# Two-layer graph and FFN kernel: the closing of attention groups moved and its quotient placed on GpSimd, the L1 graph layer projecting ahead of its gather, counts handed on through ScalarE

**Trace summary.** The page is one execution under the profiler, slowest core; times in us unless marked ns, Lnnn a source line. Parts: engine busy times, 40 slices in busy tenths (PEclk is TensorE's granted clock), DMA queues, the critical chain, the costliest instruction groups (busy, mean ns, idle before and its releaser), DMA issues. The chain is left out here.

```text
span 2310.5 us, 42910 instructions
## 1 busy us (share of the span) xinstructions
PE 1786.8 (77%) x13881; PEld 1133.5 (49%) x13881; DVE 1529.8 (66%) x3189; ACT 1228.1 (53%) x2333; POOL 463.7 (20%) x421
## 2 busy tenths in 40 slices
PE   4578873488888449724659999999999997399997
PEld 4345552367777118512434555555555556155554
DVE  5546656277777782674777766767776754677886
ACT  3498872156565010113555888888888882244332
POOL 0000000500000320000003555555555560000000
PEclk7699995599999869856888999999999997599999
DMA  8030000555654110010783112001001000000001
GB/s 327 5 105 1 0 1 1 178 188 195 219 191 142 54 36 1 5 34 6 146 166 90 33 48 75 15 26 38 18 22 38 1 2 1 0 1 0 0 0 37
DMA packets 110640, 141.22 MB, mean 61 GB/s; under 512 B 31080, under 2 KB 95664, under 8 KB 106928
## 3 DMA queue, kind: packets, MB, share of 16 engines
q1 hardware_dynamic: 104496, 114.35, 16.4%
q10 hardware_dynamic: 2944, 16.84, 2.7%
q0 software_dynamic: 3072, 8.39, 1.1%
HBM read 104.24 MB, written 35.19 MB: 60 GB/s over the span
## 5 line engine op out<-in xcount | busy, mean ns | idle before, releaser
L1700 POOL TENSOR_TENSOR att_p_lo<-att_prob,att_p_hi 128x512 f16<-128x512 f32 x342 | 394.6, 1155 | 684.4 <-ACT att_p_hi L1684 676.3
L1719 DVE TENSOR_REDUCE att_part<-att_probe 128x1 f32<-128x512 f32 x494 | 341.2, 691 | 185.1 <-PE att_probe L1615 185.1
L1683 ACT ACTIVATE att_prob<-att_score 128x512 f32<-128x512 f32 x342 | 204.4, 598 | 105.7 <-PE att_score L1607 72.2
L1633 PE MATMUL att_out<-a1m_v,att_p_hi 128*128 128x129 f16 x2048 | 246.3, 220 | 0.7 <-POOL att_p_lo L1700 0.6
L1635 PE MATMUL att_out<-a1m_v,att_p_lo 128*128 128x65 f16 x2048 | 231.1, 192 | 0.0
L1605 PE MATMUL att_score<-a1m_qk 97*128 97x512 f16 x512 | 195.6, 382 | 22.2 <-DVE att_p_lo L1750 20.6
L1635 PEld LDWEIGHTS att_out<-a1m_v,att_p_lo 128*128 128x128 f16 x2048 | 183.8, 98 | 56.6
L1615 PE MATMUL att_probe<-a1m_qk 96*128 96x512 f16 x494 | 188.8, 382 | 27.1 <-DVE att_part L1719 26.8
L1684 ACT ACTIVATE att_p_hi<-att_score 128x512 f16<-128x512 f32 x342 | 202.9, 593 | 0.0
L1606 PE MATMUL att_score<-a1m_qk 96*128 96x512 f16 x512 | 194.9, 381 | 0.0
L1607 PE MATMUL att_score<-a1m_qk 96*128 96x512 f16 x512 | 193.6, 378 | 0.0
(11 more groups left out here) (470 smaller groups left out, 4587.3 us busy)
## 6 DMA issues: line engine op xcount, KB each, us to landing
e_raw<-in_L_ffn_W SPq DMA_DIRECT2D x46, 1024.0 KB, 5.9
adj_raw<-in_adj SPq DMA_DIRECT2D x16, 1024.0 KB, 6.6
a1m_qk<-qk_dram ACTq DMA_DIRECT2D x16, 768.0 KB, 8.0
h_slots<-cos_zeros SPq DMA_DIRECT2D x23, 256.0 KB, 3.3
e_rows<-h_slots SPq DMA_DIRECT2D x23, 256.0 KB, 5.1
y_slots<-e_y SPq DMA_DIRECT2D x23, 256.0 KB, 2.2
v_dram<-a1h_V SPq DMA_DIRECT2D x32, 130.0 KB, 6.1
a1m_v<-v_dram ACTq DMA_DIRECT2D x8, 520.0 KB, 9.0
```

Source lines behind the costliest of these rows:

```text
L1633: pe.matmul(out[b][:, q, 0:2 * UP + 1], lhsT=p_hi[m % NB][:, qq], rhs=v[h % 2][:, c, 0:2 * UP + 1], start=c == 0 and q % 2 == 0, stop=Fals ...
L1683: act.activation(prob[i % PB][:, :], bank[:, :], ACT.Exp).then_inc(prob_done, 1)
L1700: pool.tensor_tensor(p_lo[m % NB][:, :], prob[i % PB][:, :], p_hi[m % NB][:, :], ALU.subtract).then_inc(pool_low, 1)
L1719: dve.tensor_reduce(part[r // T % 2][:, r % T // G, r % G:r % G + 1], bank[:, :], AXF, ALU.max).then_inc(reduced, 1)
```

**Old kernel.**

| what | value |
|---|---|
| time, median of 3 (lowest, highest) | 2309.65 us (2308.03, 2310.61) |
| profiled execution: own time, span | 2312.27 us, 2310.5 us |
| PE busy | 1786.8 us (77%) |
| DVE busy | 1529.8 us (66%) |
| ACT busy | 1228.1 us (53%) |
| POOL busy | 463.7 us (20%) |

**Reference program.**

```python
def _L1_gnn_ref(X, A, W_nb, b_nb, W_line, b_line, neibor_num):   # neibor_num = 64
    Ab = A > 0
    keep = Ab & (jnp.cumsum(Ab.astype(jnp.int32), axis=1) <= neibor_num)
    cnt = keep.sum(axis=1, keepdims=True).astype(X.dtype)
    nb_mean = (keep.astype(X.dtype) @ X) / jnp.maximum(cnt, 1.0)
    xj = jax.nn.leaky_relu(nb_mean @ W_nb.T + b_nb)
    xi = jax.nn.leaky_relu(X @ W_line.T + b_line)
    return xi + jnp.where(cnt > 0, xj, jnp.zeros((), X.dtype))

# attention of the L1 FFN block: 8 heads, q and k of 96, v of 64
attn = jax.nn.softmax(jnp.einsum('bhqd,bhkd->bhqk', q, k) * scale, axis=-1)
o = jnp.einsum('bhqk,bhkd->bhqd', attn, v)
...
x = x + _L1_gnn_ref(_layernorm(x, axis=-1), adj, W_nb, b_nb, W_line, b_line, 64)
x = x + _L1_ffn_ref(_layernorm(x, axis=-1)[None], ...)[0]
```

**Modification.** The counts: the running sum and its product with ones are gone; ScalarE copies each count bank to float16, and the next chunk adds the last row of that copy by a matrix that picks it. Loops are written out. The gather: the projection of all tiles comes first, both weights side by side; the projected rows are split into high and low parts and gathered, then divided, biased, bent and added; the means and their turn are gone, and so are the token-major parts of the normalized `x`. Attention: VectorE's closing of a group is at tile 9 instead of 7 and stops at the sum; GpSimd makes the quotient ahead of tile 11's low part.

```diff
@@ -1146,19 +1146,17 @@
                    tile_expert, h_slots, y_slots)
-def keep_first_neighbors(nc, adjT, diag, upper, ones16, x, y_slots, slots, weights):
+def keep_first_neighbors(nc, adjT, diag, upper, last_row, x, y_slots, slots, weights):
     YB = 2 * L0_K
     with ExitStack() as ctx:
         s = Scope(nc, ctx, "keep_")
...
+        carry = [s.sb(f"carry{g}", [P, GN], F16) for g in range(G)]
         fetched = [s.sb(f"fetched{i}", [P, D]) for i in range(YB)]
         fetch_done, added = [s.sem(f"fetch{i}") for i in range(YB)], s.sem("added")
         count = [s.ps(f"count{i}", [P, GN]) for i in range(8)]
...
+        restored, counted, carried, kept = (s.sem(n) for n in ("restored", "counted", "carried", "kept"))
         block = ctx.enter_context(nc.Block())
         @block.gpsimd
@@ -1172,146 +1170,135 @@
         @block.tensor
         def _(pe):
...
+            for c in range(T):
+                pe.wait_ge(restored, c + 1)
                 for g in range(G):
                     n = G * c + g
...
+                    if n >= 8:
                         pe.wait_ge(kept, n - 7)
                     gg = slice(g * GN, (g + 1) * GN)
...
-                    pe.matmul(count[b][:, :], lhsT=ones16[:, :], rhs=before[p % 2][:, gg], start=False, stop=True).then_inc(counted, 1)
-            each(pe, T, 4, chunk)
+                    own = pe.matmul(count[n % 8][:, :], lhsT=upper[:, :], rhs=adjT[:, c, gg], start=True, stop=c == 0)
+                    if c:
+                        pe.wait_ge(carried, n - G + 1)
+                        own = pe.matmul(count[n % 8][:, :], lhsT=last_row[:, :], rhs=carry[g][:, :], start=False, stop=True)
+                    own.then_inc(counted, 1)
+        @block.scalar
+        def _(act):
+            for n in range(G * T):
+                act.wait_ge(counted, n + 1)
+                act.activation(carry[n % G][:, :], count[n % 8][:, :], ACT.Copy).then_inc(carried, 1)
         @block.vector
         def _(dve):
...
-                dve.tensor_tensor(before[1 - p % 2][:, :].unsqueeze(1), before[p % 2][:, :].unsqueeze(1), adjT[:, ds(c, 1), :],
-                                  ALU.add).then_inc(summed, 1)
...
+            for c in range(T):
+                dve.tensor_copy(adjT[:, c, c * P:(c + 1) * P], diag[:, c, :]).then_inc(restored, 1)
+            for c in range(T):
                 for g in range(G):
...
+                    n, gg = G * c + g, slice(g * GN, (g + 1) * GN)
+                    dve.wait_ge(carried, n + 1)
+                    dve.scalar_tensor_tensor(adjT[:, c, gg], count[n % 8][:, :], float(NEIGHBORS), adjT[:, c, gg],
+                                             ALU.is_le, ALU.mult).then_inc(kept, 1)
                 for k in range(L0_K):
...
+                    n = L0_K * c + k
+                    dve.wait_ge(fetch_done[n % YB], 16 * (n // YB + 1))
                     if k:
...
-def neighbor_mean(nc, keep, xn_hi, xn_lo, mean, has):
+                        dve.wait_ge(added, n)
+                    dve.scalar_tensor_tensor(x[:, c, :], fetched[n % YB][:, :], weights[:, k, c:c + 1], x[:, c, :],
+                                             ALU.mult, ALU.add).then_inc(added, 1)
+def project_and_gather(nc, a, x, xnT, W_both, keep, y_hi, y_lo):
     NB = 4
     with ExitStack() as ctx:
...
+        s = Scope(nc, ctx, "go_")
+        b_line, b_nb = s.sb("b_line", [P, D]), s.sb("b_nb", [P, D])
+        val = [s.sb(f"val{i}", [P, D]) for i in range(NB)]
+        leaky = [s.sb(f"leaky{i}", [P, D]) for i in range(NB)]
+        inv, cnt, has = ([s.sb(f"{n}{i}", [P, 1]) for i in range(NB)] for n in ("inv", "cnt", "has"))
+        prod = [s.ps(f"prod{i}", [P, 2 * D]) for i in range(NB)]
         total = [s.ps(f"total{i}", [P, 512]) for i in range(NB)]
...
+        loaded, made, hi_done, lo_done, summed = (s.sem(n) for n in ("loaded", "made", "hi", "lo", "summed"))
+        biased, bent, added, counted, inverted = (s.sem(n) for n in ("biased", "bent", "added", "counted", "inverted"))
         block = ctx.enter_context(nc.Block())
+        @block.sync
+        def _(sp):
+            for b, src in zip((b_line, b_nb), (a["L1_gnn_b_line"], a["L1_gnn_b_nb"])):
+                sp.dma_start(b[:, :], src.unsqueeze(0).to_broadcast([P, D])).then_inc(loaded, 16)
         @block.tensor
         def _(pe):
...
+            def project(t, p):
                 if past(t, NB):
...
+                    pe.wait_ge(lo_done, t - NB + 1)
+                for k in range(KD):
+                    last = matmul3(pe, prod[p][:, :], xnT[0][:, k, ds(t * P, P)], xnT[1][:, k, ds(t * P, P)],
+                                   W_both[0][:, k, :], W_both[1][:, k, :], k == 0, k == KD - 1)
+                last.then_inc(made, 1)
+            def gather(t, p):
+                if past(t, NB):
+                    pe.wait_ge(biased, T + t - NB + 1)
                 for c in range(T):
...
+                    if not past(t, 1):
+                        pe.wait_ge(lo_done, c + 1)
+                    pe.matmul(total[p][:, 0:D + 1], lhsT=keep[:, c, ds(t * P, P)], rhs=y_hi[:, c, 0:D + 1], start=c == 0, stop=False)
+                    last = pe.matmul(total[p][:, 0:D], lhsT=keep[:, c, ds(t * P, P)], rhs=y_lo[:, c, :], start=False, stop=c == T - 1)
                 last.then_inc(summed, 1)
...
+            each(pe, T, NB, project)
+            each(pe, T, NB, gather)
+        @block.scalar
+        def _(act):
+            def split(t, p):
+                act.wait_ge(made, t + 1)
+                act.activation(y_hi[:, ds(t, 1), 0:D], prod[p][:, D:2 * D].unsqueeze(1), ACT.Copy, scale=UNWS).then_inc(hi_done, 1)
+            each(act, T, NB, split)
         @block.vector
         def _(dve):
...
+            dve.memset(y_hi[:, :, D:D + 1], 1.0)
+            dve.wait_ge(loaded, 32)
+            def bend_and_add(u, t, p, weight):
+                dve.wait_ge(biased, u + 1)
+                dve.scalar_tensor_tensor(leaky[p][:, :], val[p][:, :], 0.01, val[p][:, :], ALU.mult, ALU.max).then_inc(bent, 1)
+                xt = x[:, ds(t, 1), :]
+                dve.wait_ge(bent, u + 1)
+                if weight is None:
+                    dve.tensor_tensor(xt, leaky[p][:, :].unsqueeze(1), xt, ALU.add).then_inc(added, 1)
+                else:
+                    dve.scalar_tensor_tensor(xt, leaky[p][:, :].unsqueeze(1), weight, xt, ALU.mult, ALU.add).then_inc(added, 1)
+            def line(t, p):
+                dve.wait_ge(hi_done, t + 1)
+                dve.scalar_tensor_tensor(val[p][:, :], prod[p][:, 0:D], UNWS, b_line[:, :], ALU.mult, ALU.add).then_inc(biased, 1)
+                dve.scalar_tensor_tensor(y_lo[:, ds(t, 1), :], prod[p][:, D:2 * D].unsqueeze(1), UNWS, y_hi[:, ds(t, 1), 0:D],
+                                         ALU.mult, ALU.subtract).then_inc(lo_done, 1)
+                bend_and_add(t, t, p, None)
+            def neighbors(t, p):
                 dve.wait_ge(summed, t + 1)
...
+                dve.tensor_scalar(has[p][:, :], total[p][:, D:D + 1], 0.0, None, ALU.is_gt)
                 dve.tensor_scalar(cnt[p][:, :], total[p][:, D:D + 1], 1.0, None, ALU.max).then_inc(counted, 1)
                 dve.wait_ge(counted, t + 1)
                 dve.reciprocal(inv[p][:, :], cnt[p][:, :]).then_inc(inverted, 1)
                 dve.wait_ge(inverted, t + 1)
...
-def gnn_outputs(nc, a, x, xnT, meanT, W_line, W_nb, has):
...
-def make_triangle(nc, upper, ones16):
+                if not past(t, 1):
+                    dve.wait_ge(added, T)
+                dve.scalar_tensor_tensor(val[p][:, :], total[p][:, 0:D], inv[p][:, :], b_nb[:, :], ALU.mult,
+                                         ALU.add).then_inc(biased, 1)
+                bend_and_add(T + t, t, p, has[p][:, :])
+            each(dve, T, NB, line)
+            each(dve, T, NB, neighbors)
+def make_triangle(nc, upper, last_row):
     with ExitStack() as ctx:
         s = Scope(nc, ctx, "tri_")
@@ -1320,9 +1307,11 @@
         @block.gpsimd
         def _(pool):
...
+            pool.memset(last_row[:, :], 1.0).then_inc(filled, 1)
             pool.memset(upper[:, :], 1.0).then_inc(filled, 1)
...
+            pool.wait_ge(filled, 2)
+            pool.affine_select(out=last_row[:, :], in_=last_row[:, :], compare_op=ALU.is_ge, fill=0.0, base=1 - P,
+                               pattern=[[0, P]], channel_multiplier=1)
             pool.affine_select(out=upper[:, :], in_=upper[:, :], compare_op=ALU.is_ge, fill=0.0, base=0,
                                pattern=[[1, P]], channel_multiplier=-1)
@@ -1331,22 +1320,17 @@
     with ExitStack() as ctx:
         s = Scope(nc, ctx, "g1_")
         xnT = s.sb("xnT_hi", [P, KD, N], F16), s.sb("xnT_lo", [P, KD, N], F16)
...
+        y_hi, y_lo = s.sb("y_hi", [P, T, D + 2], F16), s.sb("y_lo", [P, T, D], F16)
+        W_both = s.sb("W_both_hi", [P, KD, 2 * D], F16), s.sb("W_both_lo", [P, KD, 2 * D], F16)
+        upper, last_row = s.sb("upper", [P, P], F16), s.sb("last_row", [P, P], F16)
```

(88 more changed lines are left out.)

16 lines of the change are left out of this document (removed).

**Estimate beforehand.** VectorE was taken to pace the graph layer's count and output stages, TensorE to bound attention, stalled by late row maxima. Graph layer 53 us plus attention 22 us gave 75, taken as 74: 2236 us, range 2219 to 2254 us.

**Effect.** The kernel now needs 4.0% less time.

| | before | after |
|---|---|---|
| time, median of 4 each (lowest, highest) | 2310.13 us (2308.03, 2311.24) | 2216.24 us (2215.22, 2220.75) |
| ratio | | 0.9598 (95% interval 0.9582 to 0.9615) |
| profiled execution: own time, span | 2312.27, 2310.5 us | 2215.22, 2213.4 us |
| PE busy | 1786.8 us | 1765.5 us |
| DVE busy | 1529.8 us | 1477.5 us |

What follows compares the result with a forecast made beforehand.

Steps and rivals of the forecast that it cites:

- a stall that was to remain and did not: Attention: closing two tiles later fits the usual 0.53 us idle, except in one group of three where a low part precedes.
- an overlap put at little: Graph layer: the gather keeps its 58 us less only a little overlap with the projection, within 88 us.
- the start of the stage, put at nothing: Count stage: only the running sum was priced, 1.22 us a chunk over 16 chunks; no term for the start.
- Counts, forecast 19.5 us: Count stage of the L1 graph layer: VectorE's running sum goes, 1.22 us a chunk over 16 chunks.
- The counts handed on through ScalarE and TensorE: Count stage: the ScalarE copy replacing the running sum is expected to hide, costing nothing.
- Normalization, forecast 4 us: Graph layer normalization: one operation a tile, 0.42 us, goes; waits on ScalarE eat part; 4 us gained.
- Gather and outputs, forecast 30 us: Graph layer: means 60, turning 17, outputs 41, together 118 us, become 88 us with the projected gather.
- The four operations a tile at 1.6 us: Projection: four VectorE operations a tile at 0.42 us, 1.6 us with overlap, 26 us, plus 3 us to start.
- the closing of the last tile: End of gather and outputs: closing the last tile costs about 2.5 us.
- Attention, forecast 22 us: Attention: a closing loses 1.0 us between row maxima; the change regains 0.7 us a group over 32 groups.
- The turned row's stall stays: Attention: the stall at the turned row remains after the change, so no gain was counted there.
- The strongest way to the other side: Serial count chain, costly projection work and closings colliding with the turned row, all three needed: near 2320 us; slower: chance 0.02.

**Why the direction was right and the size too small.**

The kernel became 93.9 us faster (2310.13 to 2216.24 us) where 74 us and at most 91 us were forecast. The main cause is work and waits of VectorE taken out of places where VectorE paced a stage or held TensorE up: by the traces attention became 30.2 us shorter, the gather with the outputs 35.5 us and the counting of kept neighbors 24.5 us. The bounds were named rightly: VectorE in the graph layer, and in attention TensorE, stalled by late row maxima. What failed are three sizes of the sum, all too small: in attention a stall that was to remain and did not (22 us forecast), in the gather an overlap put at little (30 us), and in the counts the start of the stage, put at nothing (19.5 us). Made alone, the attention edits measured 31.9 us, the new counts 28.5 us and the projected gather 33.1 us; that is 93.5 us, so within the noise the parts add, and nothing large comes from their meeting.

- *Counts, forecast 19.5 us, by the trace 24.5 us (26.6 us with this edit alone).* The forecast priced the removed running sum of VectorE by its length, 1.22 us in each of sixteen chunks. The chunks became 1.42 us shorter (4.80 to 3.38 us), as 1.35 us had passed from the sum's start to the first mask. The failed step is the start of the stage, which the sum left out: a restore loop with idle stretches of 0.43 us between its rounds and a memset of 0.9 us went too, and with the first running sum that brought the first mask from 7.4 to 1.7 us after the first restored tile. A longer wait for the first fetched rows (2.7 us, 0.6 us with the counts alone) took some back.
- *The counts handed on through ScalarE and TensorE, expected to hide behind VectorE.* They did: VectorE's masks waited 0.0 us, and ScalarE idled 30 us of the stage's 58.8 us.
- *Normalization, forecast 4 us, by the trace 2.3 us.* Sixteen low parts of VectorE went, 0.42 us each. This term was too large, as their neighbors overlapped them: the next operation started about 0.34 us after each (866.04 and 866.38 us in the kernel before), 5.4 us in all, and VectorE waits 6.4 us for ScalarE's high parts where it waited 3.8 us.
- *Gather and outputs, forecast 30 us (88 us instead of 118), by the trace 35.5 us (83.5 instead of 119.0).* The failed step is the overlap of projection and gather, put at "a little". The forecast gave VectorE's part of the projection 29 us and let the gather begin little before its end. VectorE did take 28.3 us, but the gather started 22.6 us after the projection, since each chunk waits only for its own low part; VectorE still had three tiles to split. With the gather held until all were closed TensorE waited 5.53 us and the stage took 90.4 us. The four operations a tile at 1.6 us were right (1.54 us), as was the closing of the last tile (2.5 us forecast, 3.1 us to the next stage's first instruction). The gather itself changed little, 57.9 us from first to last matmul instead of 58.4 us. Its first 4.2 us no longer ran at a granted clock of 0.50, as TensorE came to it from the projection without idling, which is worth about 1.8 us; a new wait of 1.3 us for the last low parts took most of that back.
- *Attention, forecast 22 us (0.7 us in each of 32 groups), by the trace 30.2 us.* This is the largest miss, and two numbers made it. The larger is the failed step: of the 1.0 us that a closing was seen to lose, 0.3 us a group was left in the forecast as a remaining stall, for the groups where a low part comes right ahead of the later closing. There the closing does lose 0.39 us, but the turned row one tile later (the next group's negated maximum, turned through a score bank) loses 0.04 us instead of 0.43 us: the two stalls share one delay, so nothing was added. The other is that the closing was priced by one instance that lost 1.0 us, and that was the cheapest of the three kinds of group (by which tiles have their low part on VectorE). The quotient took 0.42 us there, but 0.65 to 0.67 us in the two kinds where it met a low part of GpSimd, and those closings lost 1.17 us; the average is 1.1 us. From the second group on, a group became 1.05 us shorter on average (21.59 to 20.54 us), not 0.7 us. The first group, in which no closing falls, was 0.9 us longer in the changed kernel's trace; over five traces it took 20.3 to 21.3 us, and no mechanism is claimed for that.
- *The cause in attention, a closing that must fit into what VectorE has free between two row maxima, is shown.* VectorE idles 0.53 us there. With the closing at the later tile, reciprocal and sum alone leave the maxima at their undisturbed 1.22 us in the two kinds where no low part comes right ahead; with the quotient on VectorE as well they are 1.54 us apart or more. With the quotient put back on VectorE the attention stage took 684.7 us, with the closing put back at the old tile 682.8 us, with both edits 672.0 us, with neither 702.2 us. Both the wait for ScalarE's copy and the quotient had to go.
- *The turned row's stall stays,* as forecast: TensorE's score waits 19.6 us for VectorE's low part before and after.
- *The strongest way to the other side,* a serial chain of counts through ScalarE and TensorE, a costly projection and a collision with the turned row in every group, did not come about: the collision happened in one kind of group only and cost nothing.
- *Stretches that the change does not touch* give 4.6 of the 97.1 us by the spans. The kernels' traces differ by as much there without cause in the code (the stretch up to attention lies between 218.2 and 227.5 us), so no mechanism is claimed for it.

**What to carry to other kernels.**

Where two engines hand one buffer back and forth with no slack, price a periodic extra job as what it adds beyond the idle gap, wait included, and do so for every kind of period: one instance can be the cheapest, and an operation that reads SBUF twice on VectorE can be longer where GpSimd is at work. Two stalls that lie within one tile of each other may share their delay, so a remaining stall should be subtracted before a new one is charged. Where a stage hands over chunk by chunk, the next stage can start before the producer is done, as long as each chunk is ready when its turn comes; and a removed operation takes its neighbors' waits and its set-up along.

**What the runs showed of the hardware.**

VectorE's quotient (two SBUF operands, 128x256 float32) and GpSimd's low parts (two SBUF operands, 128x512) held each other up, and which of them waited went by which had started first. Where no low part was under way when the quotient started, it took 0.42 to 0.43 us. Where one was, the quotient ended 0.28 us after that low part did, however long that took: 0.65 to 0.67 us in two of the three kinds of group in the kernel before, and, in the changed kernel with the quotient put back on VectorE, up to 1.25 us in the second kind and 1.34 us in the third. Where the low part started with the quotient or just after it, the quotient kept its 0.43 us and the low part took 1.25 to 1.44 us instead of 1.15 us. One quotient of the kernel before (VectorE, then GpSimd; the second of the two low parts ends at 1305.24 us, the quotient at 1305.52 us):

```profile
1304.85 0.67 DVE L1714 TENSOR_TENSOR a_heads<-att_total,att_inv 128x256 f32<-128x256 f32 x1
1302.87 2.37 POOL L1700 TENSOR_TENSOR att_p_lo<-att_prob,att_p_hi 128x512 f16<-128x512 f32 x2 [1.28 <-ACT att_p_hi L1684]
```

Two of the changed kernel with the quotient put back on VectorE. In the first the low part had started 0.18 us earlier, in the second it started with the quotient:

```profile
1388.67 1.25 DVE L1698 TENSOR_TENSOR a_heads<-att_total,att_inv 128x256 f32<-128x256 f32 x1
1387.33 2.32 POOL L1684 TENSOR_TENSOR att_p_lo<-att_prob,att_p_hi 128x512 f16<-128x512 f32 x2 [1.33 <-ACT att_p_hi L1668]
```

```profile
1263.49 0.43 DVE L1698 TENSOR_TENSOR a_heads<-att_total,att_inv 128x256 f32<-128x256 f32 x1
1263.48 1.44 POOL L1684 TENSOR_TENSOR att_p_lo<-att_prob,att_p_hi 128x512 f16<-128x512 f32 x1 [0.19 <-ACT att_p_hi L1668]
```

The closing's sum on VectorE, which reads one operand from PSUM and one from SBUF, kept its 0.39 to 0.40 us under a low part. On GpSimd the quotient takes 0.61 us (605 to 613 ns over 32), and no VectorE instruction with two SBUF operands ran beside it. The table of the Trainium skill, GPSIMD Engine Reference, section 1 Specifications, says that GpSimd's SBUF interfaces are shared with VectorE and that VectorE instructions with two SBUF inputs contend for them; these lengths agree with that.

Sixteen small copies of 128x128 on VectorE, written out, took 1.9 us in all. In a loop of four rounds they took 4.9 us from the first start to the last end, with 0.43 to 0.44 us idle ahead of each of the last two rounds.
